# Cross attention of a decoder layer, tiled by 512 queries and 4 heads, with scores computed twice

**Profile.** One profiled execution on the slowest core, in us unless ns is written; L12 is line 12 of the kernel. 1 busy time (PEld: TensorE's weight loads), 2 busy tenths in 40 slices (PEclk: granted clock), 3 DMA queues, 4 the chain that ended last, 5 costly groups with the idle time before them and its releaser, 6 DMA issues. The chain is left out here.

```text
span 2247.2 us, 46369 instructions
## 1 busy us (share of the span) xinstructions
PE 1934.5 (86%) x16856; PEld 1297.1 (58%) x16856; DVE 1409.0 (63%) x3261; ACT 1230.8 (55%) x1774; POOL 293.5 (13%) x277
## 2 busy tenths in 40 slices
PE   5989779999999999999999736899999996199990
PEld 4556547767677777777777423433333324188880
DVE  5233478878787878888788634888888834111112
ACT  1211168878787878788788313565666671022220
POOL 3000050000000000000000341111001000500005
PEclk9999989999999999999999876999999996599995
DMA  5900061111111111111010169000000002145544
GB/s 155 108 1 0 1 196 26 26 27 26 27 26 27 26 26 26 27 26 26 14 15 2 64 121 107 23 26 9 18 9 18 1 1 81 57 156 193 192 151 117
DMA packets 114871, 122.27 MB, mean 54 GB/s; under 512 B 41774, under 2 KB 103606, under 8 KB 114654
## 3 DMA queue, kind: packets, MB, share of 16 engines
q1 hardware_dynamic: 110302, 108.22, 20.4%
q0 software_dynamic: 4352, 11.09, 1.6%
HBM read 94.02 MB, written 26.58 MB: 54 GB/s over the span
## 5 line engine op out<-in xcount | busy, mean ns | idle before, releaser
L561 ACT ACTIVATE probsT_mem<-pT 128x512 f32<-128x512 f32 x512 | 305.7, 597 | 166.5 <-PE pT L543 155.2
L1029 ACT ACTIVATE probsT_mem<-pS 128x1024 f32<-128x1024 f32 (+3 forms) x320 | 273.3, 896 | 166.4 <-PE pS L969 85.4
L571 DVE COPY probsT_mem<-pT 128x512 f32<-128x512 f32 (+1 forms) x512 | 249.2, 487 | 141.2 <-PE pT L543 137.7
L543 PE MATMUL pT<-ident,x_mem 128*128 128x128 f32 (+1 forms) x1664 | 267.9, 288 | 28.3 <-issue 27.6
L482 PE MATMUL pS<-k_mem,qm_mem 128*128 128x512 bf16 (+1 forms) x1024 | 265.1, 341 | 11.5 <-DMA qm_mem<-cq_parts 9.6
L522 ACT ACTIVATE x_mem<-x_mem,m_row 128x1024 f32<-128x1024 f32 (+1 forms) x256 | 245.5, 959 | 11.5 <-DVE m_row L504 11.5
L543 PEld LDWEIGHTS pT<-ident,x_mem 128*128 128x128 f32 (+1 forms) x1664 | 191.0, 144 | 95.8 <-issue 55.7
L953 PE MATMUL pT<-k_mem,qm_mem 115*128 115x512 bf16 (+3 forms) x424 | 143.7, 357 | 54.6 <-DMA qm_mem<-fq_parts 46.9
L1073 DVE TENSOR_REDUCE x_mem<-pT 128x1 f32<-128x512 f32 x253 | 166.5, 683 | 23.8 <-PE pT L953 23.1
L966 PE MATMUL pS<-qm_mem,k_mem 115*128 115x512 bf16 (+3 forms) x640 | 177.1, 350 | 2.1 <-ACT probsT_mem L1029 1.1
L979 PE MATMUL pV<-probsT_mem,v_aug 128*17 128x512 f32 (+3 forms) x1280 | 148.6, 536 | 0.0
(11 more groups left out here) (229 smaller groups left out, 3247.7 us busy)
## 6 DMA issues: line engine op xcount, KB each, us to landing
k_mem<-in_L_ffn_fc_w SPq DMA_DIRECT2D x32, 1024.0 KB, 8.1
qm_mem<-cq_parts SPq DMA_DIRECT2D x128, 64.0 KB, 4.6
k_mem<-fk_parts SPq DMA_DIRECT2D x28, 256.0 KB, 15.6
qm_mem<-fq_parts SPq DMA_DIRECT2D x112, 64.0 KB, 2.4
k_mem<-ck_parts SPq DMA_DIRECT2D x8, 800.5 KB, 33.3
qm_mem<-in_mask_1x1xSxS_fk SPq DMA_DIRECT2D x8, 800.5 KB, 5.1
k_mem<-in_mask_1x1xSxS_fk SPq DMA_DIRECT2D x8, 800.5 KB, 5.4
slots_in<-causal SPq DMA_DIRECT2D x1, 4096.0 KB, 15.3
```

The costliest lines, as they stand in the source:

```text
L543: mm = pe.transpose(pT[0:rows, j % 2, n * P:(n + 1) * P], scores_of(st, i)[:, kt * P:kt * P + rows], ident[:, :])
L561: act.activation(out, src, ACT.Copy).then_inc(st.evac_a, 2 if j + 2 >= len(groups) and j == 0 else 1)
L571: dve.tensor_copy(out, src).then_inc(st.evac_d, 2 if j + 2 >= len(groups) and j == 1 else 1)
L1029: act.activation(c_probs[:, slot % 4, 2 * what:2 * what + 2, off:QB], pS[:, 2 * what:2 * what + 2, 0:QB - off], ACT.Exp, scale=-1.0).then_ ...
```

**Timings so far.**

- time, median of 3 runs (range): 2252.34 us (2251.04 to 2252.82)
- the profiled execution: its time, its span: 2248.96 us, 2247.2 us
- busy share of the span, PE / DVE / ACT / POOL: 86% / 63% / 55% / 13%
- first and last score matmul of the cross attention: 299.8 us, 1229.7 us
- busy from 500 to 1200 us, of 700: PE / DVE / ACT / POOL: 675.46 / 588.87 / 573.36 / 60.45 us
- the granted clock of TensorE in that stretch: 0.97 of full speed
- busy from 1420 to 1800 us (causal stage), of 380: PE / DVE / ACT / POOL: 364.50 / 316.63 / 242.03 / 38.71 us

**Reference program.**

```python
qh = split_heads(q @ Wq + bq); kh = split_heads(k @ Wk + bk); vh = split_heads(v @ Wv + bv)
logits = einsum('bhqd,bhkd->bhqk', qh, kh) / sqrt(16)
logits = logits + mask * -1e9
attn = softmax(logits, axis=-1)
out = einsum('bhqk,bhkd->bhqd', attn, vh)
return merge_heads(out) @ Wo + bo
```

**Modification.** Stage B is written with the functions of stage C, which now take the stage as an argument. A slot is one tile of 128 keys (the last has 65) for 512 queries and 4 heads; there are 16 blocks of 13 slots. The scores are computed in 64 pieces of 400 keys a block for the minimum, with the mask added, and again turned. The mask is scaled by 1e9 once by GpSimd during the self-attention and stored to DRAM; scaled rows are loaded again for each 128 queries of each group of 4 heads, and for each block of 512 queries 13 pieces are turned by TensorE. To the turned scores of heads 0 and 1 the mask is added by GpSimd after a copy by ScalarE, to those of heads 2 and 3 by VectorE straight from PSUM; ScalarE then takes the exponential in place. The layer norm behind the stage goes by blocks of 512 queries.

```diff
-            for t, m, first, last in b_tiles(pe):
-                pe_tile(pe, B, t, b_shape(t), b_shape(t), b_shape(t), first, last)
+            heads_pe(pe, B)          # likewise heads_act, heads_dve, heads_pool, cross_sync
 class HeadsStage:
+    self.masked = not causal_keys
+    self.lead, self.lag = (2, 1) if causal_keys else (3, 2)
+    tiles = [TQ * (qb + 1) if causal_keys else KC for qb, g in BLOCKS]
+    def pieces(self, n, tq):
+        if self.masked:
+            return [(0, 400), (400, 400), (800, 400), (1200, 401)]
+    def by_pool(self, slot, pair):
+        return pair == 0
+    def steps(self, slot):
+        yield from (("score", item) for item in self.quarter(slot, 0))
+        yield "chunk", 0
+        if self.masked and slot:
+            yield "probs", slot - 1
+        yield from (("score", item) for item in self.quarter(slot, 1))
+        yield "chunk", 1
+        yield from (("score", item) for item in self.quarter(slot, 2))
+        if slot >= self.lag:
+            yield "values", slot - self.lag
+        if self.shifts_in(slot) is not None:
+            yield "shifts", self.shifts_in(slot)
+        yield from (("score", item) for item in self.quarter(slot, 3))
+        if self.turn_in(slot) is not None:
+            yield "turn", self.turn_in(slot)
...
 heads_pe:
+    if kind == "turn":
+        k = y_claim(pe, st, y)       # one of three PSUM banks
+        for tq in range(TQ):
+            mm = pe.transpose(y_bank(k)[0:rows, tq * P:(tq + 1) * P], mask_stage[:, what % 2, tq, 0:rows], ident[:, :])
+    elif slot and st.by_pool(slot - 1, what):
+        pe.wait_ge(st.copied, st.pool_count(slot - 1, what))
+    elif slot:
+        pe.wait_ge(st.dve_added, st.dve_count(slot - 1))
 heads_act:
+    act.activation(out, pS[0:rows, 2 * what:2 * what + 2, :], ACT.Copy).then_inc(st.copied, 1)
+    elif kind == "probs":
+        for pair in (1, 0):
+            act.activation(out, out, ACT.Exp, scale=-1.0).then_inc(st.probs, 1)
 heads_dve:
+    dve.tensor_tensor_reduce(scores, scores, mask, 1.0, FAR, ALU.add, ALU.min, out).then_inc(st.y_free[k % 3], 1)
+    dve.tensor_tensor(st.probs_of[0:rows, slot % 4, 2:4, :], pS[0:rows, 2:4, :],
+                      mask_turned(kt)[0:rows, :].unsqueeze(1).to_broadcast([rows, 2, QB]), ALU.add)
 heads_pool:
+    pool.tensor_tensor(sums, sums, mask_turned(kt)[0:rows, :].unsqueeze(1).to_broadcast([rows, 2, QB]), ALU.add)
+def pool_scale(pool):
+    for t in range(NT):
+        pool.tensor_scalar(mask_rows[t % 2], mask_rows[t % 2], NEG_SCALE, None, ALU.mult).then_inc(scale_done, 1)
+def sync_scale(sp):
+    for t in range(NT + 1):
+        sp.dma_start(mask_rows[t % 2], mask_raw[t * P:(t + 1) * P, :]).then_inc(scale_in[t % 2], 16)
+        sp.dma_start(mask2[(t - 1) * P:t * P, :], mask_rows[(t - 1) % 2]).then_inc(scale_out[(t - 1) % 2], 16)
+def block_norm(dve, n):
+    for t in range(TQ * n, TQ * (n + 1)):
+        dve.tensor_scalar(h_sb[:, t, :], x_sb[:, t, :], meanvar[:, t, 0:1], rstd[:, t:t + 1], ALU.subtract, ALU.mult)
```

More of the change, by code:

```diff
@@ L228, in decoder_program @@
[L228 to L242, removed]
@@ L465, in dve_values @@
                                   bias_v[0:rows, :].rearrange("p (h d) -> p h d", h=NH), ALU.add).then_inc(val_ready, 1)
[L472 to L503, removed]
-                dve.tensor_tensor_reduce(x[:, wa:width], pS_flat[:, wa:width], mask[:, wa:width], 1.0,
-                                         m_half[:, s:s + 1], ALU.add, ALU.min, m_row[:, s:s + 1])\
-                   .then_inc(st.minimum, 1)
@@ L547, in evac_args @@
-        def evac_args(i, width, groups, j):
-            tiles = groups[j]
-            rows = key_rows(width, tiles[-1])
-            return (probsT[0:rows, i % GH, tiles[0]:tiles[-1] + 1, :],
-                    pT[0:rows, j % 2, 0:len(tiles) * P].rearrange("p (k q) -> p k q", q=P))
-        def act_evac(act, st, t, i, width, groups, j):
-            if j >= len(groups):
-                return
-            u = NH * t + i
-            act.wait_ge(st.turned, turned_count(groups, u, j))
-            if j == 0:
-                act.wait_ge(st.values, u + 1)
-            out, src = evac_args(i, width, groups, j)
-            act.activation(out, src, ACT.Copy).then_inc(st.evac_a, 2 if j + 2 >= len(groups) and j == 0 else 1)
@@ L722, in act_tile @@
-        def act_tile(act, st, t, shape, next_shape, before, first, last):
-            width, groups = shape
-            if first:
-                for step in range(2):
-                    act_probs(act, st, t, 0, width, groups, step)
-            for i in range(NH):
-                later = ahead(t, i, 1, shape, next_shape, last)
-                group = finished_group(t, i, shape, before, first)
-                for step in range(2):
-                    if later:
-                        act_probs(act, st, *later, step)
-                    act_evac(act, st, t, i, width, groups, 2 * step)
-                    if step == 0 and group and i % GH == OUT_AT:
-                        act_values_out(act, st, *group[0:2])
-                if i == C_AT and not first:
-                    act_cT(act, st, t - 1)
-            if last:
-                act_values_out(act, st, t, NH // GH - 1)
-                act_cT(act, st, t)
@@ L863, in y_bank, with y_claim, y_taken @@
             return (pT[:, 0, :], pT[:, 1, :], pM[:, :])[k % 3]
-        def y_claim(pe, y):
+        def y_claim(pe, st, y):
             k = y.next()
             if k >= 3:
-                pe.wait_ge(C.y_free[k % 3], k // 3)
+                pe.wait_ge(st.y_free[k % 3], k // 3)
             return k
-        def y_taken(eng, y):
+        def y_taken(eng, st, y):
             k = y.next()
-            eng.wait_ge(C.y_full, k + 1)
+            eng.wait_ge(st.y_full, k + 1)
             return k
-        def c_steps(slot):
-            yield from (("score", item) for item in c_quarter(slot, 0))
-            yield "chunk", 0
-            yield from (("score", item) for item in c_quarter(slot, 1))
-            yield "chunk", 1
-            yield from (("score", item) for item in c_quarter(slot, 2))
-            if slot:
-                yield "values", slot - 1
-            if c_shifts_in(slot) is not None:
-                yield "shifts", c_shifts_in(slot)
-            yield from (("score", item) for item in c_quarter(slot, 3))
-            if c_finished(slot, 1) is not None:
-                yield "heads", c_finished(slot, 1)
-            if c_finished(slot, 2) is not None and c_finished(slot, 2) % NG == NG - 1:
-                yield "headsT", c_finished(slot, 2)
-            if c_finished(slot, 3) is not None and c_finished(slot, 3) % NG == NG - 1:
-                yield "project", c_finished(slot, 3)
@@ L896, in c_program @@
-        def c_program():
-            yield from ((0, "score", item) for item in early)
-            yield 0, "shifts", 0
-            for slot in range(C_CHUNKS):
-                yield from ((slot, kind, what) for kind, what in c_steps(slot))
-            last = len(C_BLOCKS) - 1
-            yield C_CHUNKS, "values", C_CHUNKS - 1
-            yield C_CHUNKS, "heads", last
-            yield C_CHUNKS, "headsT", last
-            yield C_CHUNKS, "project", last
-        def c_is_last_item(item):
-            return item == c_items(item[0])[-1]
@@ L911, in c_is_first_item @@
-        def c_is_first_item(item):
-            return item == c_items(item[0])[0]
-        def c_y_places():
-            k, found = 0, {}
-            for slot, kind, what in c_program():
-                if kind != "score":
-                    found[kind, what] = k
-                elif c_is_last_item(what):
-                    found["scores of", what[0]] = k
-                k += {"score": 1, "shifts": GH, "heads": 1, "headsT": 2, "project": 2}.get(kind, 0)
-            return found
-        c_y_at = c_y_places()
@@ L927, in c_wait_freed, with y_skip @@
-        def c_wait_freed(eng, kind, what, count):
-            first = c_y_at[kind, what]
-            for k in range(max(first, first + count - 3), first + count):
-                eng.wait_ge(C.y_free[k % 3], k // 3 + 1)
-        def c_wait_scores(eng, n):
-            last = c_y_at["scores of", n]
-            for k in range(last - 2, last + 1):
-                eng.wait_ge(C.y_free[k % 3], k // 3 + 1)
-        def causal_pe(pe):
+        def y_skip(y, kind):
+            for _ in range({"score": 1, "turn": 1, "shifts": GH, "heads": 1, "headsT": 2, "project": 2}.get(kind, 0)):
+                y.next()
@@ new lines, in wait_freed, with wait_item, mask_turned @@
+        def wait_freed(eng, st, kind, what, count):
+            first = st.y_at[kind, what]
+            for k in range(max(first, first + count - 3), first + count):
+                eng.wait_ge(st.y_free[k % 3], k // 3 + 1)
+        def wait_item(eng, st, item):
+            last = st.y_at["score", item]
+            for k in range(max(0, last - 2), last + 1):
```

(224 more changed lines are left out.)

803 lines of the change are left out of this document (318 added, 485 removed).

**Estimate beforehand.** The prediction took TensorE to bound the cross attention before and VectorE after; 50 us of lead, 800 for 195 slots and 70 for the end made 920 us against some 940, giving 2232 us, between 2150 and 2310.

**Effect.** Change in run time: -1.7%.

The changed kernel takes 2213.4 us (median of 4 runs, 2212.11 to 2215.19) against 2251.69 us of the kernel before in the same comparison: a ratio of 0.9833, 95% interval 0.9816 to 0.985, 38.3 us less. The time lies inside the range that was given, 19 us under the point.

What follows compares the result with a forecast made beforehand.

Steps and rivals of the forecast that it cites:

- TensorE bounds the stage before: Cross attention of the kernel before: TensorE takes 3.37 us per head of a 128-query tile, nearly without gaps, 256 of them.
- A slot needs about 3.0 us of TensorE, and VectorE, at 3.8, sets the pace: Cross attention, per slot: TensorE about 3.0 us with mask turns included, VectorE 3.8 us in all, so VectorE sets the pace.
- A piece of 400 columns takes 0.50 us: VectorE's masked minimum in the cross attention: 0.50 us per 400 columns, from 0.61 us for 512 and 0.34 for 256.
- The addition of 1024: VectorE's addition in each cross-attention slot: put at 1.14 us, one a slot.
- 4.1 us a slot in practice, 195 slots: Cross-attention slots: 4.1 us each, as the causal stage's most loaded engine does not reach its sum either; 800 us for 195.
- the rest (heads, residual, norms): VectorE's other work in a cross-attention slot: raises its sum from 3.6 us for pieces and addition to 3.8 us.
- The lead, 50 us: Start of the cross attention: 64 pieces ahead of the first slot and the shifts, 50 us.
- ScalarE needs about 3.4 us a slot and paces the last 13: Cross attention: copy and two exponentials of 1024, with shifts and turned masks, about 3.4 us; last 13 slots wait for ScalarE.
- The end, put at 70 us: End of the cross attention: the last 13 slots, without pieces, with the drain and two norms, 70 us.
- Mask scaling fits beside the self-attention: Self-attention: scaling 16 mask tiles of 4.3 us on GpSimd, with their transfers, fits beside it.
- The other side: waits at the three banks, or GpSimd slowing VectorE, 4.5 us a slot: Cross attention: pieces wait for TensorE or GpSimd's additions slow VectorE; 4.5 us a slot, kernel about 2310 us; slower 0.34.
- The stage before: Cross attention of the kernel before: some 940 us, against 920 us forecast for the changed one.

**Why the prediction was right, and which of its terms missed.**

The main cause: the cross attention was paced by TensorE before (busy 675 of 700 us in its middle) and is paced by VectorE now (746 of 780), in most slots, at a somewhat shorter time. A slot is the work on one tile of 128 keys for 512 queries and 4 heads; a piece is the masked minimum over 400 keys. From the first score matmul to the last projection it took 299.8 to 1246.8 us before and takes 299.8 to 1209.8 now, 37 us less. Of these, 7 are lost again behind the stage: two blocks' norms are left for its end, and the next stage's first transposes start 1256.0 us and 1226.1 us into the span. That leaves 30; the profiled spans differ by 33.7 us, the other 4 coming from later stages, and the medians by 38.3.

- *TensorE bounds the stage before.* Borne out: with 6 of 13 small matmuls of the product with the values left out, an estimated 125 us of TensorE's work, the kernel before took 2150.4 us, 101 to 109 less, with VectorE up from 418 to 467 of 500 us.
- *A slot needs about 3.0 us of TensorE, and VectorE, at 3.8, sets the pace.* Right for ordinary slots. They take 3.76 us. With VectorE's pieces halved they stop at 3.13, with TensorE waiting 0.16 us of that, so its own work is some 2.97 us. With 0.43 us more for TensorE they stay at 3.76 to 3.78. But over the whole stage TensorE was busy 3.2 us a slot (631 us over 195), and the sum spread the mask turns over all slots: one that has a turn needs some 3.43 us of TensorE (3.68 us with halved pieces, 0.25 of it a wait) and takes 3.88, with a wait of 0.46 us for a bank. The additional 0.43 us lengthened these in full. It cost some 37 us of the whole kernel's time, so TensorE's room is smaller than the average says.
- *A piece of 400 columns takes 0.50 us.* It takes 0.53 behind another piece. The rows it was taken from were of pieces that write their sums to SBUF; the new pieces write theirs over the scores in PSUM. With two of three written to SBUF as bf16 a piece took 0.49 to 0.50 us and the kernel 27 us less than the changed one. In the causal stage the same move to PSUM, as f32 in both kernels, took 512 columns from 0.61 to 0.65 us, so the place of the output alone, without a change of type, has this price. This term was mis-sized by some 25 to 30 us over 1024 pieces. The addition of 1024, put at 1.14 us, took 1.13 to 1.14.
- *4.1 us a slot in practice, 195 slots.* Measured 4.04, and this closeness is in part luck. VectorE's busy time was 3.83 us a slot where its sum was put at 3.8: the pieces were put too short, and the rest (heads, residual, norms) too long. Its waits came to 0.17 us a slot (33 us in all) where 0.3 was allowed. The allowance was taken from the causal stage; here the slots above 3.76 are those at block ends (4.9 to 9.0 us), where TensorE waits for GpSimd to split the minima and for banks, and where at the end of a block of queries (9.0) VectorE adds the residual and takes statistics; those where heads are divided (4.3); and those with mask turns (3.9).
- *The lead, 50 us.* It took 66 to TensorE's first slot and 69 to VectorE's first addition: TensorE waited 8.5 and 9.9 us for pieces of the mask to land before it could turn them, 18.4 us together. From 300 to 328 us DMA was busy 92% and the granted clock of TensorE 0.50, the lower of its two levels, as it had been already in the 5 us ahead of the stage. The two waits in TensorE's timeline:

```profile
309.54 1.12 PE L598 MATMUL pT<-ident,xnT 128*128 128x128 f32 x4 [8.54 <-DMA xnT<-mask]
...
324.91 1.11 PE L598 MATMUL pT<-ident,xnT 128*128 128x128 f32 x4 [9.89 <-DMA xnT<-mask]
```

- *ScalarE needs about 3.4 us a slot and paces the last 13.* It does pace them, but at 2.79 us: a copy and two exponentials start 0.93 us apart on average, though each has a record of 1.02 to 1.05, and the exponential from SBUF takes 1.05 and not the 1.15 of the row it was taken from. That one also read the row's minimum, which this one does not; that the 0.10 us come from there is likely and not shown. The end, put at 70 us, took 69: 53 from the last of the 195 slots to the end of the last projection, and 16 more to the next stage's first transposes.
- *Mask scaling fits beside the self-attention.* Both kernels start the stage's first score matmul 299.8 us into the span.
- *The other side: waits at the three banks, or GpSimd slowing VectorE, 4.5 us a slot.* Neither did so. VectorE waited some 33 us in the 780 us between the first slot and the last piece. Without the mask's additions, GpSimd nearly idle, a piece kept its 0.53 us; in the changed kernel pieces beside an addition of GpSimd and pieces without one both take 0.53, and VectorE's addition 1.14 either way. The Trainium skill, "SBUF — State Buffer", section "Who interferes with whom", has a VectorE instruction with at most one SBUF input outside the two-port modes not contend with GpSimd; the pieces and VectorE's addition read one input from PSUM and one from SBUF, and the trace agrees.

The terms together: 69 + 788 + 69 make 926 us from the first score matmul to the next stage's first transposes, where 50 + 800 + 70 = 920 were reckoned. The lead missed by 19 us one way and the slots by 12 the other, so that the sum came within 6 us is luck too. The stage before was put at some 940 us; to the same point it took 956. The forecast gain of 20 us came out as 30 in this stage because the old stage was reckoned 16 us too short, mostly at its end.

What holds the gain down is the mask. With its addition to the turned scores left out the kernel took 2066.8 us (one run), with TensorE busy 624.8 of 651 us; with it 2213.4. So 147 of the 185 us by which this form without the addition lies under the kernel before (2251.7) go to adding the mask a second time, with the copy and the exponential in place that come with it.

**What to carry to other kernels.**

Where work is moved off the pacing engine, add up every other engine's part of one period, from start-to-start times of like instructions, and forecast the next pace from the largest sum; then look at the odd periods (a mask turn, a block end) one by one, as another engine can pace those while the average still shows room. Take a like instruction's time only from rows whose operands, the output too, lie in the same memories. An addition that the old form had for free inside a reduction can take back most of what the new form saves.

**What the runs showed of the hardware.**

VectorE's masked minimum of 400 columns, written over its input in PSUM, starts every 0.53 us when such pieces follow each other, and its record grows from 0.57 to 0.61 us; with two of three outputs as bf16 in SBUF it is 0.49 to 0.50 us for all three. With f32 outputs in both places 512 columns go from 0.61 us (SBUF) to 0.65 (PSUM). The price shows only behind another instruction that wrote to PSUM: the first piece behind an addition that writes to SBUF is followed after 0.49 us, and its record is 0.57. The read of the accumulator behind it takes 0.14 us after an output in PSUM and 0.08 to 0.09 after one in SBUF. TensorE with waits of 0.8 us in each slot of 3.76 kept a granted clock of 0.99; in the lead, with waits of 8.5 and 9.9 us, it was 0.68, and 0.50 up to 328 us. GpSimd's additions beside them left VectorE's pieces at 0.53 us and its additions at 1.14.
